# Output products of the scan's second half moved into the last quad, with x added by TensorE

### Which function is being tuned?

```python
x = x + attention(layernorm(x))
x = x + ffn(layernorm(x))
x = x + scan(layernorm(x))      # selective scan, 512 inner channels, 16 states
x = x + ffn(layernorm(x))       # the same feed-forward weights again

# the end of scan: y is 1024 tokens x 512 channels
return y @ out_proj_w.T         # 512 -> 256

def ffn(x):                     # 64 units, each with its own 16 hidden ones
    s = einsum('btd,dm->btm', x, Win) + bin_
    h = relu(s[..., None] * W1 + b1)
    g = einsum('btmh,mh->btm', h, W2) + b2
    return einsum('btm,md->btd', g, Wout) + bout
```

### What does the change do?

During quad 10 the identity times x (`mix_x`) now opens the sums of the first half, so that x is already in the products. In the last quad (k = 15), before the fold of that quad, PE does the same for the second half and adds channel blocks 0 to 2. The second half's sums lie in the PSUM pair that was the first decay buffer; unit 62, which would have used it, has its decay in the SBUF tile `soft`. In the feed-forward stage after the scan one channel block is left for either half, statistics and scaling read PSUM, DVE's additions to x are gone, and ACT copies the sums back into x (`keep`), ahead of the transposed copies of the first half and behind those of the second.

```diff
@@ residual_ffn
-        ps = [begun_sum if i == 0 and begun else st.ps(f"p{i}", [P, PAIR]) for i in range(4)]
+        ps = [begun_sums[i] if i < 2 and begun else st.ps(f"p{i}", [P, PAIR]) for i in range(4)]
+        mixed_tile = lambda t: ps[t // HT][:, t % HT * D:(t % HT + 1) * D]
 ...
 # POOL, before each addition of bout
+                pool.wait_ge(kept, n + 1)
 ...
 # DVE
+            if begun:
+                for h in range(2):
+                    norm.statistics(nc, dve, h, mixed_tile, mixed)
+                for h in range(2):
+                    norm.scale(nc, dve, h, mixed_tile)
+            else:
 ...
 # ACT
+            def keep(h):
+                act.wait_ge(norm.xn_ready, (h + 1) * HT)
+                for n in range(2):
+                    nc.scalar.activation(x[:, h * HT + 2 * n:h * HT + 2 * n + 2, :], two_tiles(ps[h], n), ACT.Copy)\
+                        .then_inc(kept, 1)
+            if begun:
+                keep(0)
             for h, c in [(h, c) for h in range(2) for c in range(CB)][:-1]:
 ...
+            if begun:
+                keep(1)
             act.wait_ge(units_ready, 1)
 ...
 # PE
-                    for c in range(begun if h == 0 else 0, KB):
+                    for c in range(begun, KB):
 ...
-            pe.wait_ge(added, 2)
+            pe.wait_ge(kept, 2)
@@ Norm.statistics
         for t in range(h * HT, (h + 1) * HT):
-            last = nc.vector.bn_stats(self.stats[:, t, :], x[:, t, :])
+            if mixed is not None and t % 2 == 0:
+                dve.wait_ge(mixed, t // 2 + 1)
+            last = nc.vector.bn_stats(self.stats[:, t, :], tile(t))
@@ selective_scan
-        decays = [st.ps(f"decay{i}", [P, PAIR]) for i in range(NDEC)]
+        psP = y_products[0]
+        decays = [y_products[1], st.ps("decay1", [P, PAIR])]
+        IN_SBUF = UNITS - 2
+        decay_of = lambda n: soft if n == IN_SBUF else decays[n % NDEC]
 ...
+            def mix_x(half, t):
+                nc.tensor.matmul(y_products[half][:, t * D:(t + 1) * D], const.ident[:, :], const.x_tile(half * HT + t),
+                                 start=t % 2 == 0, stop=False)
-            def mix(d, t):
-                nc.tensor.matmul(psP[:, t * D:(t + 1) * D], y[:, d, t * P:(t + 1) * P], const.out_w[:, d, :],
-                                 start=d == 0 and t % 2 == 0, stop=False)
+            def mix(half, d, t):
+                first = (half * HT + t) * P
+                nc.tensor.matmul(y_products[half][:, t * D:(t + 1) * D], y[:, d, first:first + P], const.out_w[:, d, :],
+                                 start=False, stop=False)
 ...
                     if e == 0:
                         pe.wait_ge(dt_ready, done(DB - 1))
+                        for t in range(HT):
+                            mix_x(0, t)
 ...
+                if k == BATCHES - 1:
+                    pe.wait_ge(scanned, IN_SBUF - 1)
+                    for t in range(HT):
+                        mix_x(1, t)
+                    for e in range(DB - 1):
+                        for t in range(HT):
+                            mix(1, e, t)
                 add(k)
```

More of the change, by code:

```diff
@@ L84, in __init__, with statistics @@
         self.transposed = st.sem("transposed")
-    def statistics(self, nc, dve, h, x):
+    def statistics(self, nc, dve, h, tile, mixed=None):
         for t in range(h * HT, (h + 1) * HT):
-            last = nc.vector.bn_stats(self.stats[:, t, :], x[:, t, :])
+            if mixed is not None and t % 2 == 0:
+                dve.wait_ge(mixed, t // 2 + 1)
+            last = nc.vector.bn_stats(self.stats[:, t, :], tile(t))
         last.then_inc(self.stats_steps, 1)
@@ L104, in roots, with scale @@
             .then_inc(self.root_steps, 1)
-    def scale(self, nc, dve, h, x):
+    def scale(self, nc, dve, h, tile):
         dve.wait_ge(self.root_steps, 2 * (h + 1))
         for t in range(h * HT, (h + 1) * HT):
-            nc.vector.tensor_scalar(self.xn[:, t, :], x[:, t, :], self.mv[:, t, 0:1], self.rstd[:, t:t + 1],
+            nc.vector.tensor_scalar(self.xn[:, t, :], tile(t), self.mv[:, t, 0:1], self.rstd[:, t:t + 1],
                                     ALU.subtract, ALU.mult).then_inc(self.xn_ready, 1)
@@ L132, in __init__ @@
         self.x = sb("x", [P, TT, D])
+        self.x_tile = lambda t: self.x[:, t, :]
         self.ident = sb("ident", [P, P])
@@ L515, in _ @@
                 dve.wait_ge(x_loaded[h], 16)
-                norm.statistics(nc, dve, h, const.x)
+                norm.statistics(nc, dve, h, const.x_tile)
             for h in range(2):
-                norm.scale(nc, dve, h, const.x)
+                norm.scale(nc, dve, h, const.x_tile)
             nc.vector.memset(v[:, :, :, HD:VW], 1.0).then_inc(v_ones_ready, 1)
@@ L835, in _, with residual_ffn @@
             weigh(SPANS * STEPS - 1)
-def residual_ffn(nc, const, name, branchT, branch_w, last_out=None, stored=None, x_out=None, begun=0, begun_sum=None):
+def residual_ffn(nc, const, name, branchT, branch_w, last_out=None, stored=None, x_out=None, begun=0, begun_sums=None):
     KB = branchT.shape[1]
@@ L866, in residual_ffn @@
         mixed = st.sem("mixed")
-        added = st.sem("added")
+        kept = st.sem("kept")
         copied = st.sem("copied")
@@ L926, in _ @@
                                             recips[late, cols], ALU.mult).then_inc(divided, 1)
[L927 to L935, removed]
+            if begun:
[4 more added lines that the diff above has]
+            else:
+                for h in range(2):
+                    for n in range(2):
+                        dve.wait_ge(mixed, 2 * h + n + 1)
+                        tiles = x[:, h * HT + 2 * n:h * HT + 2 * n + 2, :]
+                        nc.vector.tensor_tensor(tiles, tiles, two_tiles(ps[h], n), ALU.add).then_inc(kept, 1)
+                    dve.wait_ge(kept, 2 * (h + 1))
+                    norm.statistics(nc, dve, h, const.x_tile)
+                for h in range(2):
+                    norm.scale(nc, dve, h, const.x_tile)
             dve.wait_ge(norm.transposed, 2 * CB)
@@ L996, in _ @@
                         pe.wait_ge(divided, t + 1)
-                    for c in range(begun if h == 0 else 0, KB):
+                    for c in range(begun, KB):
                         mm = nc.tensor.matmul(ps[h][:, t * D:(t + 1) * D],
                                               branchT[:, c, (h * HT + t) * P:(h * HT + t + 1) * P], branch_w[:, c, :],
-                                              start=c == 0, stop=c == KB - 1 and (h > 0 or not begun or t % 2 == 1))
+                                              start=c == 0, stop=c == KB - 1 and (not begun or t % 2 == 1))
                     if t % 2 == 1:
@@ L1025, in _ @@
             pe.wait_ge(s_ready, 1)
-            pe.wait_ge(added, 4)
+            pe.wait_ge(kept, 4)
             pe.wait_ge(summed, len(DVE_SUMS) + 1)
@@ L1033, in _, with selective_scan @@
                         mm.then_inc(out_ready, 1)
-def selective_scan(nc, const, y, bc_rows, psP):
+def selective_scan(nc, const, y, bc_rows, y_products):
     PAD = TAPS - 1
@@ L1228, in _ @@
             for half in range(2):
-                norm.statistics(nc, dve, half, const.x)
+                norm.statistics(nc, dve, half, const.x_tile)
             for half in range(2):
-                norm.scale(nc, dve, half, const.x)
+                norm.scale(nc, dve, half, const.x_tile)
             dve.wait_ge(norm.transposed, 2 * CB)
@@ L1281, in recur @@
                 else:
-                    out = decays[n % NDEC][:, :]
-                nc.vector.tensor_tensor_scan(out, decays[n % NDEC][:, :], ins[:, n % NU, :], 0.0, ALU.mult, ALU.add)\
+                    out = decay_of(n)[:, :]
+                nc.vector.tensor_tensor_scan(out, decay_of(n)[:, :], ins[:, n % NU, :], 0.0, ALU.mult, ALU.add)\
                     .then_inc(scanned, 1)
@@ L1293, in weigh @@
                 dve.wait_ge(scanned, n + 1)
-                nc.vector.tensor_tensor(hc[:, n % NH_, :], decays[n % NDEC][:, :], cq[:, sq, :], ALU.mult)\
+                nc.vector.tensor_tensor(hc[:, n % NH_, :], decay_of(n)[:, :], cq[:, sq, :], ALU.mult)\
                     .then_inc(weighed, 1)
@@ L1411, in decay @@
                 source = decays[n][:, :] if n < PE_SPREADS else dtq[:, (d * GC + g) % NSLOT, :]
-                nc.scalar.activation(decays[n % NDEC][:, :], source, ACT.Exp,
+                if n == IN_SBUF:
+                    act.wait_ge(dt_ready, done(DB - 1))
+                nc.scalar.activation(decay_of(n)[:, :], source, ACT.Exp,
                                      scale=const.a[:, n:n + 1]).then_inc(decay_ready, 1)
@@ L1566, in _ @@
                         pe.wait_ge(dt_ready, done(DB - 1))
+                        for t in range(HT):
+                            mix_x(0, t)
                     pe.wait_ge(y_read, e + 1)
                     for t in range(HT):
-                        mix(e, t)
+                        mix(0, e, t)
```

(8 more changed lines are left out.)

### What did one profiled run look like?

How to read it: one execution, slowest core, us unless ns; L and a number is a source line. 1 busy time by engine, 2 the same in 40 slices (tenths; PEclk the granted TensorE clock), 3 DMA queues, 4 the chain that set the end, 5 groups by cost and what they waited for, 6 DMA issues and landing times. The chain is left out here.

```text
span 573.2 us, 5391 instructions; the slowest of 8 cores (566.5 to 573.2 us)
## 1 busy us (share of the span) xinstructions
PE 409.4 (71%) x1764; PEld 142.2 (25%) x1764; DVE 449.9 (78%) x443; ACT 307.7 (54%) x477; POOL 258.8 (45%) x176
## 2 busy tenths in 40 slices
PE   2987599999999999878597654754467522523966
PEld 2422122222222222153432211220122200200633
DVE  7369678988989862396668699869999999999266
ACT  2453367777778789616265583464348333432142
POOL 2443200003103000007001999599999999994061
PEclk9977799999999999888896795967768775766789
DMA  4065573332330000000019503910780375000002
GB/s 119 20 156 168 144 178 71 110 82 45 84 75 4 20 21 17 6 0 0 1 46 184 220 0 62 199 33 9 115 170 0 55 132 107 0 0 0 2 0 73
DMA packets 28044, 39.10 MB, mean 68 GB/s; under 512 B 7744, under 2 KB 19840, under 8 KB 28016
## 3 DMA queue, kind: packets, MB, share of 16 engines
q1 hardware_dynamic: 28016, 38.75, 29.5%
HBM read 16.75 MB, written 5.47 MB: 39 GB/s over the span
## 5 line engine op out<-in xcount | busy, mean ns | idle before, releaser
L541 DVE TENSOR_REDUCE attn_maxima<-attn_p 128x1 f32<-128x1024 f32 x128 | 150.6, 1219 | 25.6 <-PE attn_p L779 23.4
L1210 POOL TENSOR_TENSOR scan_in<-scan_dtxq,scan_bq 128x1024 f32<-128x1024 f32 x62 | 144.3, 2353 | 42.6 <-DMA scan_dtxq<-scan_dtx 42.6
L659 ACT ACTIVATE attn_probs<-attn_p 128x512 f32<-128x512 f32 x256 | 132.5, 627 | 38.1 <-PE attn_p L791 23.9
L1412 ACT ACTIVATE scan_decay<-scan_dtq,const_a 128x1024 f32<-128x1024 f32 x62 | 69.3, 1117 | 109.4 <-DVE scan_hc L1294 80.3
L1283 DVE TENSOR_TENSOR_SCAN scan_decay<-scan_decay,scan_in 128x1024 f32<-128x1024 f32 x48 | 109.8, 2287 | 12.5 <-POOL scan_in L1210 12.3
L1541 PE MATMUL scan_y_sum<-scan_hc,const_fold 128*32 128x512 f32 x256 | 44.2, 823 | 63.4 <-DVE scan_hc L1294 63.4
L805 PE MATMUL attn_p<-attn_probs,attn_v 128*32 128x512 f32 x512 | 69.1, 612 | 0.9 <-ACT attn_probs L659 0.8
L1294 DVE TENSOR_TENSOR scan_hc<-scan_decay,scan_cq 128x1024 f32<-128x1024 f32 x48 | 58.8, 1225 | 5.8 <-DMA scan_cq<-bc_rows 0.8
L777 PE MATMUL attn_p<-attn_k,attn_q_lo 64*128 64x512 bf16 x128 | 51.3, 405 | 7.5 <-DVE attn_maxima L541 4.9
L466 POOL TENSOR_SCALAR attn_max_parts<-attn_maxT 128x32 bf16<-128x32 f32 x8 | 1.7, 216 | 112.8 <-DVE attn_maxT L548 112.8
L779 PE MATMUL attn_p<-attn_k,attn_q_hi 64*128 64x512 bf16 x128 | 51.4, 405 | 0.0
(11 more groups left out here) (192 smaller groups left out, 539.7 us busy)
## 6 DMA issues: line engine op xcount, KB each, us to landing
scan_dtq<-scan_dt SPq DMA_DIRECT2D x14, 512.0 KB, 8.0
scan_dtxq<-scan_dtx SPq DMA_DIRECT2D x14, 512.0 KB, 8.6
qk_parts<-attn_parts SPq DMA_DIRECT2D x16, 256.0 KB
attn_q_lo<-qk_parts SPq DMA_DIRECT2D x22, 128.0 KB, 2.9
attn_q_hi<-qk_parts SPq DMA_DIRECT2D x22, 128.0 KB, 3.6
attn_k<-qk_parts SPq DMA_DIRECT2D x20, 128.0 KB, 4.7
scan_bq<-bc_rows SPq DMA_DIRECT2D x4, 512.0 KB, 6.9
scan_cq<-bc_rows SPq DMA_DIRECT2D x4, 512.0 KB, 7.9
```

Of the source, the lines that this page charges most:

```text
L541: nc.vector.tensor_reduce(maxima[i][:, c:c + 1], pair_of_unit(m)[:, :], AX.X, ALU.max, negate=True)\
L659: nc.scalar.activation(probs[s % 2][:, h, :], psT[BANK[GH * s + h]], ACT.Exp, scale=SCALE)\
L1210: nc.gpsimd.tensor_tensor(ins[:, n % NU, :], dtxq[:, (d * GC + g) % NSLOT, :], bq[:, sq, :], ALU.mult)\
L1412: nc.scalar.activation(decays[n % NDEC][:, :], source, ACT.Exp, scale=const.a[:, n:n + 1]).then_inc(decay_ready, 1)
```

### How fast was the old version?

| | us |
|---|---|
| time, median of 3 runs | 576.1 (573.64 to 607.5) |
| the profiled execution: its time | 574.96 |
| its span on the slowest core (core 1) | 573.2 |
| spans of the 8 cores | 566.5 to 573.2 |
| PE busy in the span | 409.4 (71%) |
| DVE busy | 449.9 (78%) |
| ACT busy | 307.7 (54%) |
| POOL busy | 258.8 (45%) |

### What was predicted before the run?

DVE sets the pace in the last quad, then a serial chain follows. About 6 us off that chain and 2 us for the clock sum to 8 us off 575 to 576 us: 567.5 us, between 563.0 and 572.5.

### What happened to the run time?

New time over old: 0.990, so faster.

| | before | with the change |
|---|---|---|
| time, median us (six runs of each, side by side) | 575.65 | 569.18 (567.93 to 571.03) |
| ratio to before, 95% interval | | 0.990 (0.988 to 0.992) |
| the profiled execution: time, span of its slowest core | 574.96, 573.2 (core 1) | 567.93, 566.1 (core 7) |
| PE busy, DVE busy | 409.4, 449.9 | 412.8, 450.2 |

The median of before counts one disturbed run of 607.5 us, which the ratio leaves out. By the ratio the gain is 1.0%, about 5.8 us of 575.65.

A forecast was written before the change was run, and what follows sets the result against it.

The forecast's parts named there:

- main cause: Tail behind the last read of y: three second-half channel blocks leave the serial chain, scaling begins about 6 us sooner.
- 539.2: Feed-forward stage: time in us near which DVE was expected to end the first half's statistics.
- 1.8: Tail: 1.8 us for DVE's second-half statistics (1.42) and aggregation (0.4); also about 1.8 us for eight remaining passes.
- 541.3: Feed-forward stage: time in us near which scaling was expected to begin, where it had begun at 547.5.
- a hole of 9.14 us: Last quad: TensorE's wait between its two fold groups, to take 32 moved passes of about 7 us.
- The feared case: Last quad: moved passes at low clock take 14.3 us, delay the last fold group by 5 us; time 577 us.
- the clock, counted at 2 us: Last fold group and first half's products may halve at a high clock: up to 3.6 us, 2 counted.
- the clock stays high: Last quad: TensorE busy through the hole was expected to keep its granted clock high for the work behind it.
- PSUM and SBUF as equal: Feed-forward stage: statistics and scaling reading PSUM instead of SBUF were taken to cost the same.
- two pairs of copies by ScalarE: Feed-forward stage: about 1.1 us a pair, beside transposes and unit products, so counted as nothing.
- main term: Tail before scaling: about 6 us from moved products and statistics that start without DVE's addition of x.

### Why was the prediction right, and which steps of it missed?

The output products of channel blocks 0 to 2 for the second half of the tokens (24 TensorE passes, and 8 more for x) went into the scan's last quad, TensorE adds x through the identity, and statistics and scaling read PSUM. The forecast was 567.5 us (563.0 to 572.5) and most likely a change within 2%; the measured times are 569.18 us and a ratio of 0.990 (0.988 to 0.992). The main cause is the one forecast, and two steps missed. The forecast had summed 8 us, and 5.8 were measured.

**The main cause: passes off the serial part.** Behind the last read of y the kernel is a serial chain, and 40 TensorE passes stood in it before scaling; 16 are left. The forecast put scaling 6.9 us behind the first product, 6 us sooner than before. (Its terms, 539.2 and 1.8, make 541.0; the 0.3 up to its 541.3 has no term. Eight passes at the rate of 6.92 us for 32 are 1.7 us, where it had 1.8.) In the chains of the slowest cores of the two executions it came after 7.0 in place of 13.1 us; on the quickest cores of either kernel, those at the full clock, after 4.8 in place of 11.4, 6.5 us less. With the 32 moved passes (the 24 of the blocks and 8 with x) put back behind the last read of y, those 4.8 us became 11.7, and the kernel was 0.4% slower than before (1.0037, 1.0004 to 1.0071): the whole gain was gone. Of the excess, 2.1 us in the profiled executions, 1.2 are a recurrence that stayed slow (below).

**Both halves of the change are needed.** With the products moved and x added by DVE as before, the kernel took 0.9944 (0.9912 to 0.9976) of the time before, about 3.2 us less. Three of DVE's four additions then stood in the chain to scaling, which began 7.5 us behind the first product on the quickest cores. TensorE's addition of x is worth the other 2.7 us of that stretch, but only with the products moved: with the products late, and x added by TensorE, the same stretch was 11.7 us against the 11.4 of before.

**The moved passes delay nothing.** The forecast counted about 7 us of passes in a hole of 9.14 us, TensorE's idle time before the last fold group. In the trace they took 7.9 us (518.19 to 526.04), ended 2.5 us before the last fold group, and that group came 3.8 us behind the start of recurrence 63 as before. The feared case, passes at the low rate that delay the group by 5 us, did not come.

**Missed: the clock, counted at 2 us.** The step that failed is "the clock stays high". The passes did not fill the hole to its end: TensorE was idle again for 2.1 to 3.6 us before the last fold group. Where that was up to 2.5 us the group took 1.92 to 2.45 us, and where it was 2.9 us or more, 3.11 to 3.64, nearly the old 3.64; on one core the granted clock in the group was 0.50 behind 3.6 us of idleness. By the stretches on 8 cores the group gave 0.9 us, and the products behind it some 0.3 beyond the like-for-like 6.5; they began at either level with the hole empty or full. In the time no such gain is shown: with all the second half's products late, the kernel whose hole was filled with passes thrown away took 1.0040 of the time before, and the one with an empty hole 1.0037, each to within 0.0037, some 2 us, so that a gain of 0.9 us would not be seen.

**Missed: the operands that change between PSUM and SBUF.** The forecast took PSUM and SBUF as equal for statistics and scaling, and did not speak of unit 62. Three costs, 2.2 us in all, were not in the sum:
- Unit 62 gave its PSUM buffer to the products, and its recurrence reads both inputs from SBUF: 3.46 us in place of 2.29, 1.17 us in DVE's unbroken chain. GpSimd's last input product ran beside it (519.06 to 521.42 us). With nothing of GpSimd beside it the recurrence took 2.28 us, and DVE's next operation with two SBUF inputs, which then ran beside a GpSimd weighting, took 3.41 in place of 1.23. So it is the meeting with GpSimd, not the operand's place by itself. The Trainium skill, SBUF — State Buffer, "Who interferes with whom", says that a DVE instruction with two SBUF inputs contends with a GpSimd one that reads SBUF. The traces agree: 3.46 us with such a GpSimd operation beside it, 2.28 without.
- The eight scalings took 3.67 us from PSUM and 2.65 from SBUF. TensorE transposes behind them and had needed 0.43 us a tile for that before, so it hid most of it: 0.2 us was lost up to s, the hidden units' input. The Trainium skill, VectorE: DVE Perf Modes, "Why PSUM operands drop a tier", says that fp32 with a PSUM operand runs at the base rate; the rows agree in direction, 459 ns a tile in place of 331.
- But GpSimd waits for all eight scalings before it adds bout, so its four additions ended 1.25 us behind the start of DVE's first operation on the hidden units, where they had ended 0.44 us behind it. That operation took 1.54 us in place of 0.73, and the stretch behind s 17.50 in place of 16.69. With the additions of bout left out it took 0.55 us, and the stretch 16.43.

The two pairs of copies by ScalarE, counted as free, were: the first pair ran beside the transposes (541.23 us), the second beside the unit products (543.92 to 545.00, with s at 546.04).

The sum that the runs give is 6.5 off for the products and additions, 1.3 off for the clock in the profiled execution, 2.2 on for the three costs: 5.6 us, where 5.8 were measured. Against the 8 us of the forecast the main term was 0.5 us larger, the clock 0.7 smaller, and the three costs were missing. The range held because the misses, the largest 2.2 us, were small beside the main term; that the larger main term made up for part of them was luck.

### What carries over to other kernels?

In a serial tail (this is argued from the one kernel here), move the part of an accumulation whose inputs are already there into an idle hole of the engine that does it, and look at once at what then ends last: here the other engine's additions would have kept 2.7 of 6.5 us. Look also at how long the engine is idle between the moved work and its next work. When an operand changes between PSUM and SBUF, go through the rows of DVE for GpSimd operations beside them, first of all where a PSUM buffer is given up; a meeting taken away in one place can come back at the next operation. Take stretches between fixed events on all cores before a clock effect is believed in.

### What was not expected of the hardware?

- DVE's fp32 recurrence over 1024 columns took 2.27 to 2.29 us with its decay in PSUM whether GpSimd ran or not, 2.28 us with both inputs in SBUF and GpSimd idle, and 3.46 us with both inputs in SBUF beside a GpSimd multiplication that had started 1.05 us earlier and ended 1.3 us into it. The loss, 1.17, is nearly that overlap.
- In one execution of the changed kernel the last fold group took from 1.9 to 3.64 us on different cores, and the 16 passes behind it 3.7 to 5.8 us, while the start-to-start distance of DVE's recurrences agreed to 0.01 us on all eight.
